# Diagonal tiles of a causal attention's max products issued beside diagonal score tiles of the same width

## What was changed

`MAX_OF` no longer gives position x of a head the next entry of `MAXES`. A position whose score tile is on the diagonal gets the diagonal max tile of the same chunk with the same width; the other positions take the max tiles off the diagonal in their old order. `reciprocals` and `normalise` of a finished head move on VectorE from behind the first two maxima of round 3 (19) to behind the last maximum of round 2 (18), which is the place of `sums` in `RING` and on TensorE.

```diff
-MAX_OF = {x: (side, *MAXES[n]) for side in range(2) for n, x in enumerate(OF_HEAD[side])}
+def max_beside(x, rest):
+    side, c, kt, _ = SCORES[x]
+    if kt // TPC == c:
+        t = c * TPC + TPC - 1 - kt % TPC
+        return side, t, c, (t % TPC + 1) * P
+    return side, *next(rest[side])
+
+OFF_DIAGONAL = [(t, c, w) for t, c, w in MAXES if c < t // TPC]
+REST = [iter(OFF_DIAGONAL) for _ in range(2)]
+MAX_OF = {x: max_beside(x, REST) for x in range(PT)}
...
-                            if r == 3 and k == 0 and old:
+                            if r == 2 and k == 3 and old:
                                 reciprocals(2 * (i - 2) + 1)
-                            if r == 3 and k == 1 and old:
                                 normalise(2 * (i - 2) + 1)
...
-                            if r == 19 and k == 0 and before:
+                            if r == 18 and k == 3 and before:
                                 reciprocals(2 * (i - 1))
-                            if r == 19 and k == 1 and before:
                                 normalise(2 * (i - 1))
```

More of the change, by code:

```diff
@@ L427 @@
 OF_HEAD = [x for x, t in enumerate(SCORES) if t[0] == 0], [x for x, t in enumerate(SCORES) if t[0] == 1]
-MAX_OF = {x: (side, *MAXES[n]) for side in range(2) for n, x in enumerate(OF_HEAD[side])}
+def max_beside(x, rest):
[7 more added lines that the diff above has]
+MAX_OF = {x: max_beside(x, REST) for x in range(PT)}
+assert all(sorted(MAX_OF[x][1:] for x in OF_HEAD[side]) == MAXES for side in range(2))
 FIRST = [of[0] for of in OF_HEAD]
```

## The computation

```python
logits = jnp.einsum('bqhd,bkhd->bhqk', q, k)
causal_mask = jnp.triu(jnp.ones((s, s), bool), 1)
logits = jnp.where(causal_mask, -jnp.inf, logits) * scale
att = jax.nn.softmax(logits, axis=-1)
out = jnp.einsum('bhqk,bkhd->bqhd', att, v).reshape(b, s, d)
# ... then a ternary MLP, a state-space layer and a mixture of experts
```

## The kernel as it stood

| | |
|---|---|
| time, median of 3 (us) | 2861.36 (2860.08 to 2867.32) |
| profiled execution, time (us) | 2865.23 |
| profiled execution, span (us) | 2863.5 |
| granted TensorE clock, whole span | 0.864 |
| TensorE matmul busy (us) | 2437.9 (85%) |
| VectorE busy (us) | 1848.7 (65%) |
| ScalarE busy (us) | 1457.1 (51%) |
| L744 max products, 1280 (us) | 462.4 |
| L761 score products, 1280 (us) | 465.6 |
| L620 reductions of 512-wide max tiles, 768 (us) | 501.6 |

### Its profile

How to read it: one execution, slowest core, us unless ns; L and a number is a source line. 1 busy time by engine, 2 the same in 40 slices (tenths; PEclk the granted TensorE clock), 3 DMA queues, 4 the chain that set the end, 5 groups by cost and what they waited for, 6 DMA issues and landing times. The chain is left out here.

```text
span 2863.5 us, 48102 instructions
## 1 busy us (share of the span) xinstructions
PE 2437.9 (85%) x15160; PEld 1716.5 (60%) x15160; DVE 1848.7 (65%) x4223; ACT 1457.1 (51%) x3253; POOL 573.5 (20%) x739
## 2 busy tenths in 40 slices
PE   6699999999999998587756685999999999999970
PEld 5543333333333332476626175888899999999970
DVE  5497777787777760577653835333477777777753
ACT  3346666776676664244331102322377777777740
POOL 0001111111111110367651733700000000000017
PEclk9868888897898885688868885999999999999985
DMA  4531131112311100100001014301166655555535
GB/s 167 170 46 23 24 46 23 23 24 29 40 24 24 24 2 13 46 21 15 1 10 26 0 49 161 116 23 58 44 201 195 199 198 197 194 195 194 194 123 153
DMA packets 147133, 237.21 MB, mean 83 GB/s; under 512 B 14209, under 2 KB 82833, under 8 KB 143809
## 3 DMA queue, kind: packets, MB, share of 16 engines
q1 hardware_dynamic: 125904, 204.45, 25.6%
q0 software_dynamic: 6144, 16.79, 1.8%
q10 hardware_dynamic: 14960, 14.42, 1.5%
HBM read 174.69 MB, written 49.81 MB: 78 GB/s over the span
## 5 line engine op out<-in xcount | busy, mean ns | idle before, releaser
L688 ACT ACTIVATE probs<-ps_s 128x512 f32<-128x512 f32 (+3 forms) x1280 | 601.7, 534 | 300.0 <-PE ps_s L761 289.3
L620 DVE TENSOR_REDUCE maxes<-ps_m 128x1 f32<-128x512 f32 x768 | 501.6, 683 | 196.3 <-PE ps_m L744 195.3
L744 PE MATMUL ps_m<-k_stack,q_stack 48*128 48x512 f32 (+3 forms) x1280 | 462.4, 467 | 54.8 <-DVE att L643 35.4
L761 PE MATMUL ps_s<-q_stack,k_stack 50*128 50x512 f32 (+3 forms) x1280 | 465.6, 470 | 18.5 <-ACT probs L688 14.7
L761 PEld LDWEIGHTS ps_s<-q_stack,k_stack 50*128 50x128 f32 x1280 | 234.4, 212 | 395.9 <-ACT probs L688 319.9
L776 PE MATMUL ps_o<-probs,v_stack 128*32 128x512 f32 (+3 forms) x2560 | 388.2, 645 | 6.9 <-ACT o_sb L696 6.3
L2022 ACT ACTIVATE moe_silu<-ex_ps_g 128x256 f32<-128x256 f32 (+3 forms) x376 | 158.0, 420 | 318.5 <-PE ex_ps_u L142 188.7
L744 PEld LDWEIGHTS ps_m<-k_stack,q_stack 48*128 48x128 f32 x1280 | 241.1, 212 | 87.4 <-DVE att L643 41.8
L591 POOL TENSOR_SCALAR_AFFINE_SELECT probs<-probs 128x128 f32<-128x128 f32 (+1 forms) x320 | 115.9, 362 | 875.7 <-ACT probs L688 875.7
L140 PE MATMUL ex_ps_y<-moe_dnh,moe_hh 128*128 128x256 f32 (+1 forms) x880 | 271.2, 308 | 0.0
L1972 DVE TENSOR_TENSOR moe_h<-moe_silu,ex_ps_u 128x256 f32<-128x256 f32 (+1 forms) x329 | 153.1, 465 | 157.6 <-ACT moe_silu L2022 154.2
(11 more groups left out here) (234 smaller groups left out, 4914.6 us busy)
## 6 DMA issues: line engine op xcount, KB each, us to landing
moe_up<-in_w_up SPq DMA_DIRECT2D x80, 768.0 KB, 6.5
moe_up<-in_w_up SPq DMA_DIRECT2D x40, 512.0 KB, 6.3
moe_dn<-in_w_down SPq DMA_DIRECT2D x40, 512.0 KB, 3.7
moe_dn<-in_w_down SPq DMA_DIRECT2D x40, 384.0 KB, 3.2
slots_in<-moe_zero SPq DMA_DIRECT2D x39, 256.0 KB, 2.1
moe_rows<-slots_in SPq DMA_DIRECT2D x39, 256.0 KB, 5.5
slots_out<-moe_y ACTq DMA_DIRECT2D x39, 256.0 KB, 6.7
q_k_hi<-qkh SPq DMA_DIRECT2D x8, 1024.0 KB, 4.2
```

The source lines that it names most:

```text
L620: dve.reduce_max(out, scored, AX.X).then_inc(max_used, 1)
L688: act.activation(probs[:, n % (3 * TPC), q0:], ps_s[:, n % 3, q0:], ACT.Exp, scale=SCALE)\
L744: pe.matmul(bank(("max", i * PT + x))[:, 0:w], q_st[u][at:at + STACK, t * P:(t + 1) * P], k_st[u][at:at + STACK, c * CT:c * CT + w], start ...
L761: pe.matmul(ps_s[:, n % 3, q0:], k_st[u][at:at + SCORED, kt * P:(kt + 1) * P], q_st[u][at:at + SCORED, c * CT + q0:(c + 1) * CT], start=Tr ...
```

## On the chip

The kernel now needs 4.0% less time.

| | before | after |
|---|---|---|
| time, median (us) | 2860.72 (2859.52 to 2867.32) | 2748.5 (2746.57 to 2749.83) |
| profiled execution, time (us) | 2865.23 | 2749.29 |
| profiled execution, span (us) | 2863.5 | 2747.5 |
| granted TensorE clock, whole span | 0.864 | 0.898 |
| TensorE matmul busy (us) | 2437.9 | 2342.4 |

The ratio of the times is 0.9603 (95% interval 0.9586 to 0.9619), 112 us less; the two profiled executions lie 116 us apart. All of it lies in the attention: the last normalisation started at 1138.3 us before and at 1022.1 us after, with the first at 231.0 and 229.5 us.

A forecast was written before the change was run, and what follows sets the result against it. TensorE was taken to set the attention's pace, though not by its columns alone. Gains of about 26, 38 and 16 us sum to 80 us, taking 2861 to 2781 us, range 2720 to 2838 us.

The forecast's parts named there:

- The first term: Fourth max product of rounds 3 and 19: 35.4 us of waits for normalisation fall to 0.3 us each, gaining about 26 us.
- The second term: Attention rounds: equal-width score and max tiles side by side save 2.5 us per step, 38 us in 15 steps.
- The third term: Granted TensorE clock behind the idle stretch: with shorter waits some low stretches end earlier or never begin, 16 us.
- The strongest way to the other side: End of each step: light TensorE load prolongs low clock some 6 us, about 2890 us; chance of slower 0.09.

## Looking back

### Why the prediction was right in direction and range, and what it sized wrongly

The main cause is TensorE's clock. Before, two rounds of each step gave TensorE so little to do that its granted clock fell behind them from 1.00 to 0.50, the 1.2 GHz level, for some 309 us of the attention's 908, 72 of these in the last step, which has no max products. The change shortens these rounds, and 95 us of low clock are left, 74 of them in the last step, which did not change. That this is the cause, and no by-product of less waiting, is shown by the kernel of before with dense, useless products of all 128 rows put into the two waits of each step: the rounds stayed as long, TensorE did more, and the kernel took 2781.36 us, 81 us less than before. In the profiled executions, 88 us apart, 74 us of it came in the 14 whole steps that do both kinds of product, most of the rest in the last step.

In the list, a step is called undisturbed when no low clock falls in it. No step of the kernel before was, so the run with dense products stands in for it.

- The first term, 26 us from the wait for the normalisation in the third and the nineteenth round of each step. Mechanism right, a little small. All 35.4 us of it went, where 0.3 us a wait had been left over; an undisturbed step went from 53.07 us (clock held by dense products) to 50.45 us (reciprocal and normalisation moved alone), 2.6 us, or about 37 us in the 14 whole steps.
- The second term, 38 us from narrower tiles beside each other. This is the step that failed. With the reciprocal and the normalisation moved alone, an undisturbed step takes 50.45 us; with the pairing as well, 50.23 us. That is 0.2 us a step, about 3 us. The forecast took 0.6 us off round 19, as much off rounds 17 and 18 together and 1.3 us off rounds 0 to 15. Measured at full clock, without and with the pairing, round 19 takes 1.87 and 1.70 us, round 17 2.77 and 2.73, round 18 3.05 and 2.99, and rounds 0 to 15 gained nothing: round 0 went from 2.39 to 2.18 us, but round 1 from 2.88 to 3.15. That the exponentials and the products with V pace these rounds is a reading of the timeline; no run varied them. The total ratios, 0.9623 without and 0.9603 with the pairing, have overlapping intervals. In the old order the pairing was worth more: alone it made an undisturbed step 1.4 us shorter (53.07 to 51.66 us) and took the kernel to 2774.21 us, mostly by way of the clock.
- The third term, 16 us from the clock, called the least certain. Right in kind, about five times too small. A step took 59.0 us on the mean before and 53.07 us with the clock held and nothing else taken away: 5.9 us, in 14 steps 83 us. The low stretch behind each of the two rounds had been seen, but its price had not been read off: a round behind round 19 takes 4.13 us at the low clock and, with the same tiles, 2.77 us at the full one.
- The sum. 83 + 37 + 3 = 123 us, less about 8 us for the few low stretches that stay in these steps after the change (50.8 us on the mean against 50.23 us undisturbed), gives 115 us, which is what the 14 steps lost; the two profiled spans lie 116 us apart. The split between clock and wait holds for this order of taking them away: the 83 us are priced with the wait in place. The forecast of 80 us came from a width term 35 us too large, a wait term 11 us too small and a clock term 59 us too small. That the result still fell in the range is in part luck: two large errors had opposite signs.
- The strongest way to the other side, that narrow tiles on both halves load TensorE so lightly that the low clock lasts longer. It did not come about. The pairing alone, with the old order, took 2774.21 us, a ratio of 0.9676, with a granted clock of 0.896: the rounds ended sooner (round 19 after 2.23 us in place of 3.30, the wait 0.5 us in place of 1.2), and 8 of the 14 whole steps had no low clock at all, where before none was free of it.

The first theory behind the experiments, that the clock falls because TensorE idles in the wait, was itself too simple. Repeating a small score product in the wait made TensorE busy 2.59 of 3.00 us in that stretch and changed neither the clock (0.865) nor the time (2867.69 us). It left 0.3 us idle in each wait, less than the 0.5 us that the pairing alone left, with which the clock mostly held: idle time alone does not account for the fall. Which difference between the dense and the small products decides stays open: they differ in rows and width, and the dense ones left no idle wait.

The Trainium skill, "TensorE: Matmul & The Clock Gate", section "A second HAM failure mode: psum-queue depth-cycling", tells of a kernel in which short idles between groups of matmuls, from cycling through PSUM banks, made the clock swing between the two levels. The trace agrees in the pattern, with 29 waits of 1.2 us on a PSUM bank and 309 us of low clock before, against none and 95 us after, most of these in the last step; what the run with small products adds is that counting idle time is not enough.

### What to carry to other kernels

Where the granted clock moves between its two levels within a repeating step, price that first: take the length of the same round at either level and multiply it out, before counting waits and columns. Two remedies for the same low stretch do not add up, so time each alone. Dense products that nobody reads, put where TensorE waits, are a quick test of whether the clock is what a wait really costs.

### What the runs showed of the hardware that was not expected

- More TensorE work made this kernel faster: two unread fp32 products in each of two rounds of a step took 81 us off 2862 us, with the granted clock over the span at 0.910 in place of 0.864 and the rounds no shorter.
- TensorE's busy time in the profile did not tell the clock. A stretch of 3 us with 2.59 us busy, many of its products small and in one half of the rows, was followed by 0.50; after the change a stretch with 2.65 us busy, with two products side by side in both halves, was not. In the last step TensorE is counted busy for 73.69 of 75.51 us, at a mean granted clock of 0.52.
- The waits that came back with a delayed normalisation, 0.8 us each, brought back about 91 us of low clock (186 against 95), though waits of 0.5 us each in the kernel with the pairing alone went with only about 2 x (1 - 0.93) x 816 = 114 us.
